# The residual add of the last stage on GpSimd, in place, and a smaller share of the rounding on ScalarE

**Profile.** The page is one execution under the profiler, slowest core; times in us unless marked ns, Lnnn a source line. Parts: engine busy times, 40 slices in busy tenths (PEclk is TensorE's granted clock), DMA queues, the critical chain, the costliest instruction groups (busy, mean ns, idle before and its releaser), DMA issues.

```text
span 551.6 us, 15666 instructions
## 1 busy us (share of the span) xinstructions
PE 477.0 (86%) x5975; PEld 383.3 (69%) x5980; DVE 467.9 (85%) x995; ACT 395.1 (72%) x619; POOL 281.1 (51%) x338
## 2 busy tenths in 40 slices
PE   0658999999999999979888999999999648886786
PEld 0546778888888888768777888988898523332443
DVE  4765899999999989876667999998888849999897
ACT  3757888888887888858455678785676458884993
POOL 3013487788888888878362534453543323440000
PEclk9979999999999999979999999999999959999799
DMA  5330001001001100000051000100000000000134
GB/s 197 109 104 21 24 19 30 25 23 23 19 19 19 57 0 1 2 22 21 2 181 46 21 20 20 40 20 20 21 20 2 0 2 0 0 0 2 38 116 152
DMA packets 17459, 20.12 MB, mean 36 GB/s; under 512 B 2389, under 2 KB 14466, under 8 KB 17410
## 3 DMA queue, kind: packets, MB, share of 16 engines
q1 hardware_dynamic: 16690, 19.39, 10.9%
q10 hardware_dynamic: 720, 0.07, 0.1%
HBM read 11.05 MB, written 4.21 MB: 28 GB/s over the span
## 4 chain that ended last, share of the span: by engine, by line
PE 21%; issue 12%; DVE 8%; POOL 5%; ACT 2%; DMA 1%; SPq 1%; DVEq 0%; POOLq 0%; ACTq 0%
PE bank L427 20%; POOL hid_w L1609 2%; POOL hid_w L1613 1%; DMA work<-x_all 1%; DVE x_all L1474 1%; ACT hid_w L999 1%; PE bank L630 1%; DVE x_all L1461 1%; DVE work L1297 1%; SPq L337 1%; DVE stats L1322 1%; DVE work L1315 1%; POOL rstd L1528 1%; ACT x_all L999 0%; DVE stats L1304 0%
## 5 line engine op out<-in xcount | busy, mean ns | idle before, releaser
L1179 DVE SCALAR_TENSOR_TENSOR work<-work,bank 128x1024 f32<-128x1024 f32 x64 | 76.5, 1216 | 18.6 <-ACT work L806 15.8
L427 PE MATMUL bank<-work,hid_w 128*128 128x256 f16 x768 | 86.5, 273 | 2.4 <-DVE work L1365 1.5
L911 ACT ACTIVATE work<-bank,b_c 128x256 f32<-128x256 f32 x128 | 52.4, 468 | 50.0 <-PE bank L427 49.9
L427 PE MATMUL bank<-hid_w,work 128*128 128x256 f16 x768 | 86.3, 273 | 0.0
L427 PEld LDWEIGHTS bank<-work,hid_w 128*128 128x128 f16 x768 | 74.8, 98 | 12.1 <-DVE work L1365 2.5
L427 PEld LDWEIGHTS bank<-hid_w,work 128*128 128x128 f16 x768 | 75.1, 98 | 8.6
L1528 POOL TENSOR_TENSOR rstd<-veps,mhalf 128x2 f32<-128x2 f32 x64 | 54.7, 855 | 38.8 <-DVE veps L1329 18.6
L806 ACT ACTIVATE work<-bank,cols 128x1024 f32<-128x1024 f32 x32 | 33.9, 1110 | 32.8 <-PE bank L553 32.8
L1297 DVE TENSOR_TENSOR work<-work 128x1024 f16<-128x1024 f32 x32 | 47.5, 1485 | 9.5 <-ACT work L916 9.4
L1600 POOL TENSOR_TENSOR work<-work,b_r 128x512 f32<-128x512 f32 x16 | 21.3, 1331 | 61.4 <-DVE work L1376 61.4
L427 PE MATMUL bank<-work,wqkv_hl 128*128 128x256 f16 x384 | 48.0, 276 | 0.5 <-DVE work L1200 0.5
(11 more groups left out here) (220 smaller groups left out, 1145.8 us busy)
## 6 DMA issues: line engine op xcount, KB each, us to landing
work<-x_all SPq DMA_DIRECT2D x16, 256.0 KB, 2.3
out_h<-x_all SPq DMA_DIRECT2D x7, 512.0 KB, 2.9
tokb<-in_x SPq DMA_DIRECT2D x16, 128.0 KB
tokb<-in_x SPq DMA_DIRECT2D x16, 122.0 KB
x_all<-in_w1T SPq DMA_DIRECT2D x1, 1024.0 KB, 11.3
x_all<-in_w2T SPq DMA_DIRECT2D x1, 1024.0 KB, 13.3
h_all<-in_wqkvT SPq DMA_DIRECT2D x1, 768.0 KB, 9.2
work<-in_w_down SPq DMA_DIRECT2D x1, 704.0 KB, 7.1
```

What stands on the lines that cost most here:

```text
L427: mm = pe.matmul(dst, lhs[a], rhs[b], start=first and n == 0, stop=last and n == 2)
L911: A(hid[k][:, g, :], bank2[k][:, g * S:(g + 1) * S], ACT.Gelu, scale=1.0 / WEIGHT_UP, bias=b1_c[:, c:c + 1]).then_inc(sem("gelu"), 1)
L1179: STT(out=f, in0=f, scalar=1.0, in1=bank2[k][:, :], op0=ALU.min, op1=ALU.max).then_inc(sem(name), 1)
```

**Old kernel.**

| what | value |
|---|---|
| median of three | 555.9 us (554.78 to 557.31) |
| profiled execution, its own time | 553.39 us |
| its span | 551.6 us |
| busy in the span: PE, DVE, ACT, POOL | 86%, 85%, 72%, 51% |
| down stage | from about 511 us to the end |
| ACT L999, 2816 columns / L1003, 1408 columns | 2.72 us / 1.47 us |
| ACT L993, 704 columns (first step) | 0.97 us |
| DVE L1461, L1463, L1465, 1408 columns each | 0.89, 0.53, 0.52 us |
| DVE L1455, L1457, 704 columns each (first step) | 0.52, 0.34 us |
| PE, one step of 24 matmuls | 3.52 us |
| DVE L1485 and L1489, one half of the last step | 0.68, 0.69 us |
| DVE L1297, 128x1024, at 257.44 us, no GpSimd add beside it | 1.23 us |
| a store of 512 KB, from issue to landing | 2.9 us |

**Computes.**

```python
def _act_fake_quant(x, clip_factor):
    scale = sigmoid(clip_factor) * max(abs(x)) / 127
    return clip(round(x / scale), -128, 127) * scale
...
h2 = _act_fake_quant(silu(gate) * up, clip_down)      # (16, 256, 704)
out = h + einsum('bsi,hi->bsh', h2, _weight_fake_quant(w_down))   # (16, 256, 256)
```

**Change tried.** GpSimd adds `o_sb` to the residual in place in `h_all`, for all steps but the last. It waits for the step's eviction and for the end of VectorE's work on the columns two steps on, which stands right before the eviction of the next step in VectorE's program. The stores read `h_all`. VectorE, before it evicts into an `o_sb`, waits for the GpSimd add that last read it, not for the store. The last step is as before. `HALVED`, the columns that ScalarE takes the constant off, goes from 1408 to 704, so that VectorE's first two operations have 2112 columns and its third 704.

```diff
-        HALVED = PW // 2
+        HALVED = PW // 4
...
             def store_dma(t, u):
                 after(sp, "out_ready", t + 1)
-                sp.dma_start(out_v[ds(t, 1)].squeeze(0), o_sb[u]).then_inc(sem(f"out_stored{u}"), 16)
+                sp.dma_start(out_v[ds(t, 1)].squeeze(0), h_all[:, ds(t * (BK * D), BK * D)].rearrange("p (k d) -> p k d", k=BK)
+                             ).then_inc(sem("out_stored"), 16)
...
-            for u in range(2):
-                sp.wait_ge(sem(f"out_stored{u}"), 8 * (NB - 2 * u))
+            sp.wait_ge(sem("out_stored"), 16 * (NB - 1))
...
                 if live(s, NB):
-                    after(dve, f"out_stored{w}", landed(s - 2, w, 1))
+                    after(dve, "out_ready", s - 1)
                 if live(s, NB) and not (isinstance(t, int) and t == NB):
                     after(dve, "down2_mm", s + 1)
-                    o = o_sb[w].rearrange("p k d -> p (k d)")
                     TT(o_sb[w], bank2[w][:, :].rearrange("p (k d) -> p k d", k=BK), rows(orow[:, :], BK), ALU.mult
                        ).then_inc(sem("o_mul"), 1)
-                    after(dve, "o_mul", s + 1)
-                    TT(o, o, h_all[:, ds(s * (BK * D), BK * D)], ALU.add).then_inc(sem("out_ready"), 1)
...
+            def residual_pool(t, u):
+                after(pool, "o_mul", t + 1)
+                if not (isinstance(t, int) and t == NB - 2):
+                    after(pool, "pq", t + PIECES + 2)
+                h = h_all[:, ds(t * (BK * D), BK * D)]
+                pool.tensor_tensor(h, o_sb[u].rearrange("p k d -> p (k d)"), h, ALU.add).then_inc(sem("out_ready"), 1)
+
+            steps(pool, NB - 1, 2, 2, residual_pool)
```

**Forecast.** VectorE was taken to bound the down stage; 555.9 - 1 (start) + 0.5 (later steps) + 1 (end) = 556.4 us, or 555.9 with a shorter GpSimd add. Forecast 555.6 us, range 551.6 to 558.0.

**After the run.** The edit cost 0.56% of the run time.

The changed kernel took 556.8 us in the median (555.66 to 561.06) against 554.85 us before (552.39 to 557.31), both over 20 runs. The ratio is 1.0056 with a 95% interval of 1.004 to 1.0073: slower by 0.56%, about 3.1 us. The two medians alone lie only 1.95 us apart: single executions of the kernel before spread over 4.9 us, with one group of times near 553 us and another near 555.5 us. The two traces give about 3 us as well: their spans are 554.6 and 551.6 us; up to the down stage they differ by less than 0.2 us (the stage begins at 510.94 and 511.13 us, by VectorE's L1447), so the whole loss is inside the stage.

What follows compares the result with a forecast made beforehand.

Steps and rivals of the forecast that it cites:

- What bounds the stage: Down stage, second to seventh step: VectorE binds at 4.30 us; its own work falls to about 3.45 us, everything could run at 3.65.
- The wait behind the eviction: Each later step: the subtraction waits for GpSimd's add, VectorE loses about 0.95 us, period 4.4 us; five steps cost about 0.5 us.
- Who waits for whom: Subtraction behind the eviction against GpSimd's add, on SBUF: VectorE was taken to wait for the add's end.
- The fast rival: Down stage: one-input operations do not wait, period 3.65 us, about 551.7 us; faster by over 0.5% had chance 0.25.
- the slow one: Down stage: GpSimd is held back, each step grows to about 5.1 us, 560 us; slower by over 0.5% had chance 0.15.
- The gain at the start: First two steps of the down stage, with no GpSimd add under way yet: gain about 1 us.
- The tail: End of the down stage: VectorE's first half add waits for GpSimd's last add, about 1 us lost.

**Why the prediction was wrong.**

I forecast 555.6 us against 555.9, in effect no change; the medians over 20 runs are 556.8 against 554.85 us, and the kernel became slower by 0.56%, about 3.1 us.

**The main cause.** VectorE's next subtraction cannot run beside GpSimd's add; it waits for its end. The add is 2.36 us long and starts up to 0.28 us after the start of an eviction of 1.22 us, so the subtraction (L1461) grew from 1.25 to 2.63 us. That wait ate the whole gain of the offload, and at the end of the kernel the same adds cost 1.7 us more. Shown by length alone: with the add cut to one column (the rest of the residual left out) the subtraction took 1.25 us, a step 3.62 instead of 4.67 us, and the kernel was 0.7% faster than before; with the add over half of the columns, 1.28 us long, it was the same.

**What bounds the stage: right.** VectorE set the 4.30 us of a step, and its own work did fall, to about 3.3 us (4.67 less the wait of 1.37). I had it at 3.45 us, and my own terms (4.30 - 1.14 + 0.36 + 0.2 - 0.2) give 3.52. What they missed is 0.23 us in front of the add: it had to wait for the eviction's result, so without it the next subtraction starts 1.13 us after the eviction instead of 2.50, which is 1.37 us less and not 1.14. That the stage could then run at about 3.65 us was right too: 3.62 and 3.64 us in the two runs in which the add was short.

**The wait behind the eviction: right in kind, too small.** The prediction gave 0.95 us a step: GpSimd's operation at 2.13 us, less the eviction. The 2.13 us are of a subtraction in an earlier stage that writes float16; this add writes float32 and takes 2.36 us (no run changed the type alone, so that the type makes the difference is not shown). And the prediction let the add start with the eviction, where it starts up to 0.28 us later. From the eviction's start it is 0.28 + 2.36 - 0.13 = 2.51 us until VectorE can run, and the subtraction wanted to run at 1.13 us: 1.38 us lost. So a step took 4.67 us and not 4.4; four such steps lost 1.43 us, where the prediction charged five with 0.5 in all. This step failed. Of the wait 0.42 us a step was missing; VectorE's own work, put 0.15 us too high, hid a part of that. The Trainium skill (GPSIMD Engine Reference, Elementwise — side-by-side cycle accounting) has 4497 ns for a float32 add of 2048 columns; half of it, as an estimate, is 2.25 us, nearer to the trace's 2.36 us than the 2.13 us that I used.

**Who waits for whom: right.** The fast rival, in which a one-input subtraction runs freely beside the add (551.7 us), fell; so did the slow one, in which GpSimd is the one held back (560 us). The Trainium skill (SBUF — State Buffer, Who interferes with whom) says that whichever of the two issues first has the shared ports for its whole instruction; the trace agrees: GpSimd, which starts first, takes 2.35 to 2.37 us every time, and VectorE bears the whole wait, 0.69 us, 1.33 us or about 1.37 us as the starts fall. With ScalarE's late delivery (GpSimd's add alone, the columns shared as before) the wait was 0.42 us in the step read.

The trace of the kernel before had rows that speak against the fast rival, and I overlooked them. Three of its TENSOR_SCALAR operations, with one input in SBUF and two or six columns, began during a GpSimd add, took 0.55 to 0.64 us and ended 0.02 or 0.03 us behind the add's recorded end. Another of two columns (L1313) took 0.17 us in 11 of its 16 executions. The same trace has the other order too: a VectorE subtraction began 0.02 us ahead of a GpSimd multiplication, kept its 1.23 us, and GpSimd took 2.34 us, where the 16 of this line have a mean of 1.34 us. So VectorE's 1.23 us had GpSimd work beside it, and was its bare length only because VectorE was first.

```profile
353.44 1.29 POOL L1600 TENSOR_TENSOR work<-work,b_r 128x512 f32<-128x512 f32 x1 [3.29 <-DVE work L1376]
354.12 0.64 DVE L1123 TENSOR_SCALAR swd<-swd 128x2 f32<-128x2 f32 x1
```

```profile
257.44 1.23 DVE L1297 TENSOR_TENSOR work<-work 128x1024 f16<-128x1024 f32 x1 [2.94 <-ACT work L916]
257.46 2.34 POOL L1560 TENSOR_TENSOR work<-work,gamma_r 128x512 f32<-128x512 f32 x1
```

**The gain at the start: half of what was said.** I took 1 us for the first steps; it was 0.47 us. The first GpSimd add already held the fourth step's subtraction (1.94 us instead of 1.25). The second eviction also waited 0.55 us for TensorE, but that cost nothing: the add began at 521.57 us, ahead of that eviction (521.96 us), and held the subtraction until 523.79 us whatever the eviction did. With the add cut to one column the gain up to the third eviction was 1.3 us.

**The tail: the right place, too small.** I took 1 us, for the half add that meets GpSimd's last add. It grew as said, from 0.69 to 2.10 us. But the eviction in front of it also waits 1.43 us for the sixth GpSimd add, which still reads the buffer to be written; since VectorE was busy with an add of its own there before, that eviction begins only 0.24 us later after the one in front of it. 0.24 and 1.41 us make the 1.66 us but for rounding. A further 0.57 us was not in the sum: the seventh store is now issued just before the two last ones, and they land later. That the stores crowd each other is not shown by a run that changes it alone, but the traces agree: where the seventh store was ready 2.6 us or more before VectorE's last add ended, the landing took 2.6 to 2.7 us from there (three kernels); where it was ready 2.3 us before, 3.1 us; and where it was ready 1.9 us before, 3.2 to 3.3 us (two kernels).

**The split of the two parts.** Against 553.32 us for the kernel before in the same series, the moved columns alone made the kernel slower by 0.35% (0.17 to 0.53%), with a step of 4.67 us and a normal tail. GpSimd's add alone made it slower by 0.43% (0.22 to 0.64%), with a step of 4.31 us as before and a tail 1.7 us late. A gain came only with an add that does not outlast the eviction: with both parts, and half of the residual left out so that the add lasted 1.28 us, the kernel took 550.09 us. That such an add also needs the moved columns is an estimate, from ScalarE's 4.2 us a step without them; it was not run. Nor does a run here show a kernel that adds the whole residual and is faster than before.

**The forecast itself** lay below my own sum. The sum, 556.4 us, had the right sign, 0.5 us slower; I then allowed for a shorter GpSimd add (it was longer) and leaned towards the fast rival, and so forecast 0.3 us faster. Against the sum the stage lost about 2.7 us more: 0.5 at the start, 0.9 in the steps, 0.7 in the tail and 0.6 in the landing.

**What to carry to other kernels.**

In this kernel work handed to GpSimd beside a busy VectorE was free only while VectorE ran an instruction that does not contend with it, an eviction from PSUM. Compare the length of the GpSimd instruction, plus its start delay, with the length of that window, and charge the excess to VectorE in full. Take the length from a row of the same operation with the same data types on both sides. Before leaning on a rival, search the trace for short operations of its kind that show two lengths for one shape: in this trace the long ones were those that waited. And check the last iteration by itself: a helper that is one step behind has its backlog exactly where nothing hides it.

**What the runs showed of the hardware.**

- A VectorE instruction that is held back by a GpSimd instruction under way is recorded from its undelayed start: it shows as 2.63 us of busy time and no idle time. VectorE was 85% busy before and after; only the mean of one shape (1.25 against 2.63 us) tells that it waits.
- The wait ends 0.12 to 0.14 us before the recorded end of the GpSimd add, in the twelve places of the changed kernel and of the one with GpSimd's add alone.
- GpSimd's float32 add in place took 1.28 us for 512 columns and 2.36 us for 1024, two in a row 4.66 us; the adds of 1024 columns took 2.35 to 2.37 us whether the VectorE operation behind them waited 0.69 or 1.38 us. An eviction from PSUM beside an add is not slowed: 1.22 us with and without.
